# V's products placed between the first sixteen steps of the q and k projections

## What was changed

Before, all 32 groups of V stand ahead of the first projection step. After, each of the 16 projection steps is followed by two groups of V, in TensorE's program and in ScalarE's. V's groups keep banks 0 to 3; the projection steps take banks 4, 5 and 6 in turn. The sums of step r - 1 now stand behind two groups of V as well as behind `project(r)`. The first attention batch waits for V's last copy, and the first value product for the last rotation.

```diff
@@ TensorE @@
-        for i_v in range(32):
+        def v_group(i_v):
             j, G, bank = i_v // 2, i_v % 2, i_v % 4
             wait_bank(bank)
             for m in range(NM):
...
         def project(r):
             b, J = r // 8, r % 8
-            out = PB[r % 4] if r < 16 else PB[6]
+            out = PB[4 + r % 3] if r < 16 else PB[6]
             e.wait_ge(S["qk_cast"], 2 * (b + 1))
-            if r < 4:
-                wait_bank(r)
-            elif r < 16:
-                e.wait_ge(S["rope_rr"], r - 3)
-            elif r > 16:
+            if 3 <= r < 16:
+                e.wait_ge(S["rope_rr"], r - 2)
+            elif r >= 16:
                 e.wait_ge(S["rope_rr"], r)
...
         for r in range(16):
             project(r)
+            v_group(2 * r)
+            v_group(2 * r + 1)
             if r:
                 rope_sums(r - 1)
         rope_sums(15)
...
                 elif n == 0:
-                    e.wait_ge(S["rope_rr"], 16)
+                    e.wait_ge(S["v_ev"], 32)
...
             if jk0 == 0 and a >= 2:
                 e.wait_ge(S["at_ev"], a - 1)
+            elif jk0 == 0:
+                e.wait_ge(S["rope_rr"], 16)
@@ VectorE @@
-            bank = PB[r % 4] if r < 16 else PB[6]
+            bank = PB[4 + r % 3] if r < 16 else PB[6]
@@ ScalarE @@
-        for i in range(32):
+        def v_out(i):
...
         for r in range(16):
-            zeroth(r)
+            v_out(2 * r)
+            v_out(2 * r + 1)
+            if r:
+                zeroth(r - 1)
+        zeroth(15)
```

## The program it belongs to

```python
# layer norm, mixture-of-experts FFN, then:
x = x + attn(layernorm(x))
# then layer norm and the same FFN again

def attn(x):                                   # 16 heads of 64
    q, k, v = split(x @ W_qkv.T)
    q, k = rope(q), rope(k)                    # x1*cos + x2*sin, -x1*sin + x2*cos
    q0 = sqrt(kc + sum(q*q)); k0 = sqrt(kc + sum(k*k))
    inner = q @ k.T - q0 * k0.T
    dis = sqrt(kc) * arccosh(max(-inner / kc, 1 + EPS))
    w = softmax(where(causal, 1 / (EPS + dis), -inf))
    return (w @ v) @ W_out.T
```

## Baseline

| what | value |
|---|---|
| time, median of 3 runs (lowest, highest) | 5596.94 us (5560.55, 5607.08) |
| the profiled execution: time, span of its slowest core | 5585.68 us, 5584.1 us |
| spans of the eight cores | 5538.7 to 5584.1 us |
| busy share of the span: PE, DVE, ACT, POOL | 66%, 55%, 47%, 7% |
| 2005 to 2028 us (end of V's products): PE, ACT, POOL busy; granted clock | 23.00, 9.47, 0.00 us; 1.00 |
| 2050 to 2070 us (projection steps): PE, DVE, POOL busy; granted clock | 10.66, 11.34, 18.77 us; 1.00 |
| 2400 to 2800 us (attention batches): PE, DVE, ACT busy; granted clock | 165.37, 318.24, 398.25 us; 0.58 |

### One profiled run, no edit

One profiled execution on the slowest core, in us unless ns is written; L12 is line 12 of the kernel. 1 busy time (PEld: TensorE's weight loads), 2 busy tenths in 40 slices (PEclk: granted clock), 3 DMA queues, 4 the chain that ended last, 5 costly groups with the idle time before them and its releaser, 6 DMA issues.

```text
span 5584.1 us, 88974 instructions; the slowest of 8 cores (5538.7 to 5584.1 us)
## 1 busy us (share of the span) xinstructions
PE 3661.6 (66%) x21624; PEld 2038.0 (36%) x21624; DVE 3055.7 (55%) x4310; ACT 2651.6 (47%) x2465; POOL 411.1 (7%) x529
## 2 busy tenths in 40 slices
PE   1699999877786164434444433353899999887881
PEld 1566666533332032212212110022566666433330
DVE  4233333465556837878878777753233333565666
ACT  2222222233332428999999999951222222333332
POOL 2000000000000241101111100002000000000002
PEclk9899999999998595555555555576999999999995
DMA  8666676799897521101101000036566666899997
GB/s 248 193 217 205 208 215 202 247 307 304 293 308 261 158 53 24 24 17 25 27 13 29 16 14 23 18 97 227 193 217 206 202 219 202 303 318 315 310 311 217
DMA packets 383042, 975.49 MB, mean 175 GB/s; under 512 B 124660, under 2 KB 157428, under 8 KB 317076
## 3 DMA queue, kind: packets, MB, share of 16 engines
q1 hardware_dynamic: 286532, 815.00, 47.0%
q10 hardware_dynamic: 73552, 112.49, 5.6%
q0 software_dynamic: 22528, 42.29, 2.5%
HBM read 806.27 MB, written 163.05 MB: 174 GB/s over the span
## 4 chain that ended last, share of the span: by engine, by line
PE 42%; DMA 19%; issue 14%; ACT 13%; DVE 10%; POOL 1%; SPq 1%; DVEq 0%; ACTq 0%; POOLq 0%
PE pp L503 35%; DMA ht<-h 9%; ACT tb L1066 6%; ACT zb L1066 6%; PE pp L518 4%; DMA ys<-yo 3%; DVE zb L992 3%; DMA y<-pool 1%; DMA xrow<-xs 1%; DMA xB<-pool 1%; PE pp L586 1%; DVE zb L977 1%; DMA pool<-x 1%; DVE yac L847 1%; SPq L263 1%
## 5 line engine op out<-in xcount | busy, mean ns | idle before, releaser
L503 PE MATMUL pp<-wu,xT 128*128 x9984 | 1389.2, 270 | 101.8 <-issue 38.7
L503 PE MATMUL pp<-wq,ht 128*128 x4992 | 1149.0, 386 | 263.8 <-DMA ht<-h 132.0
L503 PEld LDWEIGHTS pp<-wu,xT 128*128 128x128 bf16 x9984 | 956.4, 96 | 515.7 <-issue 315.5
L1066 ACT ACTIVATE gel<-pp 128x512 bf16<-128x512 f32 (+1 forms) x640 | 375.0, 586 | 1305.3 <-PE pp L503 1173.9
L832 DVE COPY hst<-pp 128x512 bf16<-128x512 bf16 (+1 forms) x640 | 265.7, 417 | 1167.9 <-PE pp L518 802.6
L1066 ACT ACTIVATE wq<-stg 128x2048 bf16<-128x2048 f32 x240 | 457.6, 1910 | 870.4 <-DMA stg<-wdn 693.4
L847 DVE TENSOR_TENSOR yac<-pp,yac 128x512 f32<-128x512 f32 x936 | 646.3, 692 | 386.6 <-PE pp L503 288.8
L503 PEld LDWEIGHTS pp<-wq,ht 128*128 128x128 bf16 x4992 | 492.1, 99 | 920.0 <-issue 505.5
L657 PE MATMUL pp<-eb,vp 128*65 128x512 bf16 (+3 forms) x640 | 236.2, 516 | 507.0 <-ACT eb L1066 273.0
L1066 ACT ACTIVATE zb<-zb 128x2048 f32<-128x2048 f32 (+1 forms) x320 | 524.1, 1638 | 0.8 <-DVE zb L992 0.7
L992 DVE SCALAR_TENSOR_TENSOR zb<-tb,consts,zb 128x2048 f32<-128x2048 f32 (+1 forms) x160 | 324.7, 2029 | 207.1 <-ACT tb L1066 206.1
(11 more groups left out here) (137 smaller groups left out, 2695.2 us busy)
## 6 DMA issues: line engine op xcount, KB each, us to landing
stg<-wup SPq DMA_DIRECT2D x256, 1024.0 KB
stg<-wdn SPq DMA_DIRECT2D x256, 1024.0 KB
ht<-h SPq DMA_DIRECT2D x288, 512.0 KB, 9.0
h<-hst ACTq DMA_DIRECT2D x288, 256.0 KB, 5.6
xrow<-xs SPq DMA_DIRECT2D x78, 256.0 KB, 3.6
ys<-yo ACTq DMA_DIRECT2D x156, 128.0 KB, 4.3
pool<-x SPq DMA_DIRECT2D x32, 512.0 KB, 8.8
ht<-h SPq DMA_DIRECT2D x32, 384.0 KB, 5.0
```

Of the source, the lines that this page charges most:

```text
L503: i = e.matmul(out, stationary[k], w_tiles[k][..., bass.ds(col, 256)], start=(k == 0), stop=(k == n - 1))
L1066: return e.activation(out=dst, in_=src, func=func, **kw)
```

## Timing with the edit

The kernel now needs 0.55% less time.

The changed kernel takes 5542.24 us, median of 20 runs (5514.52 to 5575.07); the kernel before, run beside it, 5573.78 us, median of 20 (5560.55 to 5607.08). The ratio is 0.9945, 95% interval [0.9929, 0.9961]: about 31 us less (22 to 40 us).

The account below looks back on a forecast made before the run. Projection steps were taken as GpSimd-bound, then TensorE-bound once V is laid over them, with attention ScalarE's. Sixteen 5.5 us steps, after a 9 us later start, bring scores about 26 us earlier: 5567 us predicted, range 5541 to 5588 us.

Parts of the forecast that it names:

- the two stages overlap: V's products, 57.02 us of TensorE, laid over the sixteen projection steps; first attention scores about 26 us earlier (20 to 30).
- a combined step: Projection step with V: TensorE pays 3.56 us V, 1.76 us projection, some 0.2 us sums: 5.5 us, sixteen about 88 us.
- way to the other side: Projection steps wait for the bank or store of the one before: 7.5 us each, scores 4 us later, about 5601 us.
- the gain passes to the end: After the first scores attention is ScalarE's, so an earlier start, about 26 us, should pass whole to the end.
- the late start: First projection, now ahead of V, waits for its weights' second cast at 1976.69 us; TensorE starts 9 us later.
- GpSimd fills the step: Projection steps before the change: GpSimd's squares and store issue set 3.92 us a step, against 1.76 us of TensorE products.

## Looking back

### Why the prediction was right, and where its steps missed

**Right: the two stages overlap, and the longer one is paid.** The prediction said that V's products would fill the time in which TensorE waited in the projection steps, that a combined step would take 5.5 us at TensorE's pace, and that attention would start about 26 us earlier. The step took 5.31 us, at a granted clock of 1.00, with TensorE busy 73.63 of 74 us. This stage, from the last cast of V's weights to the first scores, was 137.3 us before (mean of eight cores) and 111.6 us after (mean of the four cores whose products of V took the full-clock 379 ns): 25.7 us less. This is the main cause of the measured 0.55% (31 us, interval 22 to 40 us, of 5573.78 us). With V put back ahead of the steps and the new banks kept, the stage took 138.6 us and the time was that of before (ratio 0.9994 [0.9964, 1.0024]). With only half of V's groups between the steps it took 107.8 us (ratio 0.9951 [0.9927, 0.9975]), a step still 3.9 us as with none: the groups are free as long as TensorE's work fits in the step. The prediction's way to the other side, a step of 7.5 us because it waits for the bank or the store of the one before, did not occur.

That the saving lies so near the forecast is partly luck. The steps cost TensorE 5.31 us, not 5.5 us, 3 us less over sixteen. Against that stand two costs that the prediction had at nothing: on core 0 the first projection and the first two groups of V took 2.9 us more at the lower clock, and cores 2 and 3 waited 1.8 and 2.0 us at their first sums.

**Right: the gain passes to the end.** From the first to the last scores all cores took 1549.0 to 1552.3 us before and 1548.6 to 1550.6 us after, so attention neither gave back nor added anything. From the last scores to the end of the span it was 1916.4 to 1932.6 us before and 1918.6 to 1934.6 us after; a few us could hide in that spread.

**Right in size, wrong in what it is worth: the late start.** The prediction charged 9 us because the first projection, now ahead of V, waits for its weights. From the end of the last cast of V's weights to the first projection it was 7.3 to 10.9 us on cores 0 to 3, but it is no 9 us that could be had back. With two groups of V put into it, and the casts of the next paragraph out of the way in both kernels, the stage was only 1.4 us shorter (107.4 against 108.8 us), and counted from the first projection on 2.5 us: at the low clock after a long idle stretch these groups took 5.6 to 5.8 us, not 3.45 us, the weights still ended last, and 1.7 us of cover was lost at the end.

**Missed: VectorE's order.** VectorE casts the second set of q and k weights ahead of the first rotation. Before, that was over 40 us before the rotation was due and cost nothing. Core 0 before the change, the last of these casts and the first rotation:

```profile
1985.83 0.69 DVE L920 CAST wqk<-pool 128x1024 bf16<-128x1024 f32 x1 [3.61 <-DMA pool<-wqkvT]
2026.73 0.42 DVE L934 TENSOR_TENSOR rt<-pp,creps 128x256 f32<-128x256 f32 x1 [40.21 <-PE pp L605]
```

Now the rotation is due at once. Cores 2, 3 and 4 waited 1.79, 1.99 and 2.22 us at the first sums. With V started early, and nothing else altered, TensorE waited there 4.0 us on core 0, 1.7 to 6.6 us on all eight, and the stage got no shorter (110.4 to 116.8 us). With the casts moved behind the fourth rotation the wait was gone on all cores, the time from the first projection to the first scores fell from between 100.8 and 105.2 us to between 99.5 and 101.1 us, and the stage from 111.6 to 108.8 us.

**Missed: "GpSimd fills the step".** The prediction took GpSimd's 3.92 us a step as what limits the steps before the change. With 1.4 us of stores a step moved to ScalarE (one execution), GpSimd was busy 10.80 in place of 18.82 of 20 us and the stage stayed at 137.4 to 140.1 us on five of six cores at full clock (133.9 us on the sixth). The steps are also held by the round from products over rotation and squares to the sums, the more so as TensorE's granted clock was 0.83 there. The forecast didn't suffer, since it used only the measured 3.92 us, and since V's products fill any such wait, whoever causes it. How the 3.9 us divide between the two stays open.

**The time itself** came out at 5542.24 us, 25 us below the predicted 5567 us, near the lower end of its range (5541 to 5588 us). Most of that is the starting point: 5567 us and 26 us of saving make 5593 us, and the median of twenty runs of before was 5573.78 us, 19 us lower. The remaining 5.5 us are the saving of the medians, 31.5 us and not 26 us, and lie inside its interval.

### What to carry to other kernels

Where a stage with a full engine stands beside one in which that engine waits on a round of other engines, put the work of the first between the steps of the second, and price a step as the larger of the two times. Work moved in is free until the full engine's work in a step is as long as the round; beyond that each piece lengthens the step by what it saved ahead of it. Half of the groups did as well here (107.8 us against 111.6 us for all of them, 108.8 us with the casts out of the way), as those left ahead also covered the arrival of the next weights. Separate banks permit this, but are worth nothing alone. After such a move look again at what the other engines do ahead of their first step: a cast that had 40 us to spare is suddenly in the way, and an idle gap at the start may be worth far less than its length (1.4 to 2.5 us of some 9 us here).

### What the runs showed of the hardware that wasn't expected

The order that fills TensorE's waits also went with a higher clock. In the steps of the kernel before, core 3 was granted 1.00 in the first 20 us and 0.90 and 0.93 in the next two windows of 20 us with TensorE busy 11.25 and 11.47 us; the other cores had 0.76 to 1.00. With half of V between them, core 0 had 1.00 in three such windows, busy 19.36 to 19.92 us, and so had the other seven. The first products after an idle stretch ran at the lower level (0.50, 1.2 GHz): at the start of the changed stage 16 products of 256 columns took 3.57 us, later 1.91 us at 1.00 (2.4 GHz).

There is a granted clock between the two levels, 0.50 and 1.00. Core 5 after the change, the windows of its first steps and of the others:

```profile
1980.00:1993.40 13.40, 13.40 (x64) 7.39 (x63) 6.21 (x14) 2.36 (x12) 3.67 (x6) 0.76 0.90 143
1993.40:2083.00 89.60, 89.60 (x462) 50.06 (x461) 32.65 (x86) 32.91 (x140) 52.89 (x85) 0.81 0.10 23
```
